# First setup of both ranges on VectorE in one piece, last root and three transfers on ScalarE, orders drawn anew

## What was changed

`steps`, `phases` and `radii` of both ranges become one piece on VectorE over 128 columns, fed by one transfer, and GpSimd keeps `fractions`, `drives` and the roots. ScalarE does one exponential and one sine over both ranges. For the last chunk only, ScalarE takes the inverse root as Ln and Exp in place of GpSimd, and issues three of the last eight transfers. The four orders are drawn anew; the diff shows parts of them, and its lines of the order lists are abridged.

```diff
-        exps = [a[:, W0:W0 + 2 * TC + H] for a in areas]
+        setup = wdn_flat[:, SPARE + W0 + 848 + H:SPARE + W0 + 848 + 2 * H + 12 * TC]
+        rates2 = setup[:, 0:2 * TC]
+        slopes, log_dt, sine, cosine, turn = (setup[:, H + 2 * TC * n:H + 2 * TC * (n + 1)] for n in range(1, 6))
+        sine_cosine = setup[:, H + 6 * TC:H + 10 * TC]
+        SENT = 5
...
         def dve_order(...):
             steps()
             phases()
-            angles(0)
             unpack(0)
             radii()
+            angles(0)
             scale(0, 0)
+            fractions()
             scale(0, 1)
-            fractions()
+            drives()
             lead(0)
-            drives()
             params(0)
             coefs(0)
-            scale(0, 2)
+            inverse()
             level(0, 0)
             level(0, 1)
             level(0, 2)
-            scale(0, 3)
+            scale(0, 2)
             level(1, 0)
             level(1, 1)
             level(1, 2)
+            scale(0, 3)
+            angles(1)
             unpack(1)
-            inverse()
+            lead(1)
             rows_(0)
             scale(1, 0)
             normalise(0)
-            scale(1, 1)
-            scale(1, 2)
-            unpack(2)
-            scale(1, 3)
             begins()
-            angles(1)
-            gates(0, 0)
-            lead(1)
             params(1)
             coefs(1)
...
-        def pool_order(steps, phases, radii, fractions, drives, root, output, down):
-            steps()
-            phases()
-            radii()
+        def pool_order(fractions, drives, root, output, down):
             fractions()
+            drives()
             root(0, 0)
-            drives()
             root(1, 0)
...
-            down(2)
...
         @block.sync
-            sp.dma_start(exps[0], ins["exps0"]).then_inc(set_in[0], 16)
+            sp.dma_start(setup[:, 0:H + 6 * TC], ins["exps"]).then_inc(exps_in, 16)
...
-                sp.dma_start(exps[1][:, 0:2 * TC], ins["exps1"]).then_inc(set_in[1], 16)
...
-                for s in range(NS):
-                    for b in range(B):
-                        t0, r0 = c * TC + s * SUB, 32 * s + SUB * b
-                        sp.dma_start(out[b, t0:t0 + SUB, :], htok[r0:r0 + SUB, c, :]).then_inc(f_out, 16)
+                for n in range(NS * B if c < NCH - 1 else SENT):
+                    sp.dma_start(*stored(c, n)).then_inc(f_out, 16)
...
             def phases():
-                dt, theta, u = exps[0][:, 0:TC], em, u1[:, 0:TC]
-                step(dve.tensor_tensor(theta, ai, dt, ALU.mult))
+                theta, t1, t2 = sine, cosine, turn
+                step(dve.tensor_tensor(theta, slopes, log_dt, ALU.mult))
...
-                dve.tensor_scalar(u, t2, TWO_PI_INV, None, ALU.mult).then_inc(a_u, 1)
+                dve.tensor_scalar(expw[1][1], t2[:, TC:], TWO_PI_INV, None, ALU.mult)
+                dve.tensor_scalar(u1[:, 0:TC], t2[:, 0:TC], TWO_PI_INV, None, ALU.mult).then_inc(a_u, 1)
...
             def radii():
+                step(dve.tensor_scalar(rates2, rates2, -1.0, None, ALU.mult))
+                step(dve.tensor_tensor(t1, rates2, log_dt, ALU.mult))
...
-                dve.tensor_scalar(one, em, 1.0, None, ALU.add).then_inc(a_one, 1)
+                dve.tensor_scalar(expw[1][2], em[:, TC:], 1.0, None, ALU.add)
+                dve.tensor_scalar(power[:, 0, 0:TC], em[:, 0:TC], 1.0, None, ALU.add).then_inc(a_one, 1)
...
             def fractions():          # GpSimd
-                pool.wait_ge(sin_out, 2)
-                pool.wait_ge(p_one, 1)
+                pool.wait_ge(set_in[1], 16)
+                pool.wait_ge(sin_out, 1)
+                pool.wait_ge(a_one, 1)
...
-            def sines(r):
+            def sines():
                 tables(SILU)
-                act.wait_ge((sin_in, p_sin)[r], 1)
-                a = cc[r][:, 6:8, :]
-                act.activation(a, a, ACT.Sin).then_inc(sin_out, 1)
+                act.wait_ge(sin_in, 1)
+                act.activation(sine_cosine, sine_cosine, ACT.Sin).then_inc(sin_out, 1)
...
             def down(c):              # VectorE
-                dve.wait_ge(n_yr, 2 * c + 2)
+                if c < NCH - 1:
+                    dve.wait_ge(n_yr, 2 * c + 2)
+                else:
+                    dve.wait_ge(f_rt, 1)
...
             def down(c):              # ScalarE
+                if c == NCH - 1:
+                    tables(EXPLN)
                 act.wait_ge(f_y, c + 1)
                 act.activation(junk, ps[:, 0, :], ACT.Square, accum_out=st[:, 12:13]).then_inc(f_sy, 1)
+                if c == NCH - 1:
+                    act.wait_ge(f_sy, c + 1)
+                    act.activation(st[:, 12:13], st[:, 12:13], ACT.Ln, scale=1.0 / C, bias=tiny[:, 5:6]).then_inc(f_ln, 1)
+                    act.wait_ge(f_ln, 1)
+                    act.activation(st[:, 13:14], st[:, 12:13], ACT.Exp, scale=-0.5).then_inc(f_rt, 1)
+
+            def send():
+                act.wait_ge(f_res, NCH)
+                for n in range(SENT, NS * B):
+                    act.dma_start(*stored(NCH - 1, n)).then_inc(f_out, 16)
```

More of the change, by code:

```diff
@@ L194, in program @@
         f_xn, f_xTp, f_xT, f_gu, f_sg, f_hid, f_y, f_sy, f_res, f_out = sems("f_", "xn xTp xT gu sg hid y sy res out")
+        f_ln, f_rt, exps_in = sem("f_ln"), sem("f_rt"), sem("exps_in")
         dve_done, pool_done = sem("dve_done"), sem("pool_done")
-        p_u, p_one, p_sin, p_den, p_inv, p_drive = sems("p_", "u one sin den inv drive")
+        p_den, p_inv, p_drive = sems("p_", "den inv drive")
         N_CONST, N_SET = 2, 2
@@ L244, in dve_order @@
             normalise(0)
-            scale(1, 1)
-            scale(1, 2)
-            unpack(2)
-            scale(1, 3)
             begins()
-            angles(1)
-            gates(0, 0)
-            lead(1)
             params(1)
             coefs(1)
-            gates(0, 1)
+            scale(1, 1)
             level(2, 0)
+            unpack(2)
+            scale(1, 2)
+            gates(0, 0)
             level(2, 1)
             level(2, 2)
-            angles(2)
+            gates(0, 1)
+            scale(1, 3)
             level(3, 0)
@@ L263, in dve_order @@
             expand(0, 0)
-            lead(2)
+            angles(2)
+            rows_(1)
             expand(0, 1)
             expand(0, 2)
-            rows_(1)
+            normalise(1)
+            params(2)
             relate(0, 0)
-            normalise(1)
+            scale(2, 0)
             factors(0, 1)
+            lead(2)
+            factors(0, 0)
+            residual(0, 0)
             relate(0, 1)
+            fade(0, 0)
             invert(0, 0)
-            scale(2, 0)
             invert(0, 1)
-            factors(0, 0)
+            invert(0, 2)
@@ L276, in dve_order @@
             relate(0, 2)
-            invert(0, 2)
-            unpack(3)
-            fade(0, 0)
             gates(1, 0)
             factors(0, 2)
-            residual(0, 0)
-            params(2)
+            coefs(2)
             scale(2, 1)
+            unpack(3)
+            advance(0, 0)
+            level(4, 0)
+            residual(0, 1)
             scale(2, 2)
-            advance(0, 0)
+            fade(0, 1)
+            take_(1, 0, 1)
+            take_(1, 0, 2)
+            advance(0, 1)
@@ L287, in dve_order @@
+            take_(1, 0, 3)
+            residual(0, 2)
             scale(2, 3)
-            fade(0, 1)
-            residual(0, 1)
-            take_(1, 0, 1)
             scale(3, 0)
+            fade(0, 2)
+            scale(3, 1)
+            level(4, 1)
+            advance(0, 2)
             gates(1, 1)
[L293 to L296, removed]
+            fade(0, 3)
+            residual(0, 3)
+            level(4, 2)
             scale(3, 2)
-            fade(0, 2)
@@ L299, in dve_order @@
[L299 to L307, removed]
+            scale(3, 3)
             output(0, 0)
             expand(1, 0)
+            advance(0, 3)
             level(5, 0)
-            expand(1, 1)
             level(5, 1)
             output(0, 1)
+            expand(1, 1)
+            output(0, 2)
+            unpack(4)
@@ L314, in dve_order @@
+            expand(1, 2)
+            level(5, 2)
+            attend(0)
+            relate(1, 0)
             take_(1, 1, 1)
[L315 to L318, removed]
+            relate(1, 1)
             take_(1, 1, 2)
-            relate(1, 1)
-            attend(0)
-            scale(3, 3)
+            rows_(2)
             take_(1, 1, 3)
-            rows_(2)
+            normalise(2)
             relate(1, 2)
+            hidden(0, 0)
@@ L326, in dve_order @@
+            factors(1, 1)
+            scale(4, 0)
+            residual(1, 0)
+            scale(4, 1)
             invert(1, 0)
[L327 to L330, removed]
             invert(1, 1)
-            hidden(0, 0)
+            hidden(0, 1)
             invert(1, 2)
-            residual(1, 0)
```

(224 more changed lines are left out.)

193 lines of the change are left out of this document (78 added, 115 removed).

## The program it belongs to

```python
# 1 tokens: 192 tokens, 64 modes each, 512 channels l
dtA = (-exp(inv_A_real) + 1j*A_imag) * exp(log_dt)
h = 2 * Re(sum_n C_n * (exp(dtA_n) - 1)/A_n * exp(dtA_n * l))
# 2 attention: gated delta rule over the tokens, 16 heads
x = layernorm(h); q,k,v = silu(causal_conv4(x @ W)); q,k = l2norm
S = S*exp(g) + k (v - k.S)*beta ; o = q.S
h = h + (rmsnorm(o) * silu(gate)) @ Wo
# 3 feed-forward, weights packed in 4 bits with float16 group scales
y = (silu(x2 @ Wg) * (x2 @ Wu)) @ Wd,  x2 = layernorm(h)
out = h + y / sqrt(mean(y*y) + 1e-6)
```

## Baseline

| | |
|---|---|
| time, median of 3 runs | 307.84 us (307.56 to 307.99) |
| profiled execution: its own time, its span | 307.15 us, 305.4 us |
| spans of the cores | 303.3 to 305.4 us |
| mean granted TensorE clock of the cores | 0.937 to 0.953 |
| busy, share of span | PE 67%, VectorE (DVE) 69%, ScalarE 42%, GpSimd (POOL) 22% |

### Profiler output for the unedited kernel

How to read it: one execution, slowest core, us unless ns; L and a number is a source line. 1 busy time by engine, 2 the same in 40 slices (tenths; PEclk the granted TensorE clock), 3 DMA queues, 4 the chain that set the end, 5 groups by cost and what they waited for, 6 DMA issues and landing times.

```text
span 305.4 us, 9093 instructions; the slowest of 8 cores (303.3 to 305.4 us)
## 1 busy us (share of the span) xinstructions
PE 205.6 (67%) x3760; PEld 169.1 (55%) x3760; DVE 209.4 (69%) x517; ACT 127.5 (42%) x295; POOL 68.0 (22%) x123
## 2 busy tenths in 40 slices
PE   0000011029967389779366999999999989999990
PEld 0000011019956279658136997676899777499840
DVE  4999997846799999998989885648599223311100
ACT  2995111026997826365413500247962215221100
POOL 0888889980000100004012000032100000100000
PEclk9999999999999859769786999999999999999997
DMA  6897011010000000100002005200100000010001
GB/s 134 174 294 202 26 39 41 0 45 8 2 2 0 3 2 3 52 6 4 2 3 52 2 2 101 61 7 0 37 2 0 4 5 4 0 28 9 2 0 34
DMA packets 7401, 10.63 MB, mean 35 GB/s; under 512 B 2240, under 2 KB 4160, under 8 KB 7360
## 3 DMA queue, kind: packets, MB, share of 16 engines
q1 hardware_dynamic: 7360, 10.05, 13.4%
HBM read 9.26 MB, written 0.79 MB: 33 GB/s over the span
## 4 chain that ended last, share of the span: by engine, by line
PE 53%; DVE 5%; ACT 3%; issue 2%; POOL 1%; POOLq 0%; DVEq 0%; ACTq 0%
PE ps L1887 29%; PE ps L2074 10%; PE ps L2040 4%; PE ps L2014 2%; PE ps L2030 1%; PE ps L1996 1%; PE ps L2005 1%; DVE cv L1201 1%; PE ps L1957 1%; PE ps L1882 1%; PE ps L2031 1%; ACT xm L1823 0%; ACT arena L1802 0%; PE ps L1987 0%; DVE tab L1134 0%
## 5 line engine op out<-in xcount | busy, mean ns | idle before, releaser
L1887 PEld LDWEIGHTS ps<-x2T_sg,wgu 128*128 128x128 f32 x528 | 64.3, 199 | 6.7 <-issue 4.5
L1887 PE MATMUL ps<-x2T_sg,wgu 128*128 128x128 f32 x528 | 66.9, 284 | 0.8 <-ACT x2T_sg L1829 0.7
L1902 PE MATMUL ps<-tab 128*32 128x32 f32 x384 | 5.4, 214 | 49.0 <-DVE tab L1134 49.0
L2074 PE MATMUL ps<-wdn,hid 128*128 128x512 f32 x66 | 32.3, 605 | 0.0
L1902 PEld LDWEIGHTS ps<-tab 128*32 128x32 f32 x384 | 4.6, 125 | 49.7 <-DVE tab L1134 49.3
L1557 ACT ACT_TABLE_LOAD x22 | 28.2, 1283 | 1.1 <-PEq L2086 0.7
L1887 PE MATMUL ps<-xT,wqkv 128*128 128x128 f32 x192 | 27.9, 308 | 0.9 <-ACT xT L1670 0.9
L1887 PEld LDWEIGHTS ps<-xT,wqkv 128*128 128x128 f32 x192 | 26.7, 222 | 2.8 <-issue 1.4
L1526 POOL TENSOR_TENSOR stat<-stat,consts 128x1 f32<-128x1 f32 x6 | 3.8, 637 | 106.5 <-DVE stat L1190 106.4
L1838 ACT ACTIVATE x2T_sg<-ps 128x256 f32<-128x256 f32 (+1 forms) x18 | 6.6, 366 | 43.9 <-PE ps L1887 43.9
L1392 DVE TENSOR_TENSOR hid<-x2T_sg,ps 128x256 f32<-128x256 f32 (+1 forms) x18 | 7.1, 396 | 24.2 <-ACT x2T_sg L1838 24.0
(11 more groups left out here) (269 smaller groups left out, 469.5 us busy)
## 6 DMA issues: line engine op xcount, KB each, us to landing
wqkv<-in_wqkv SPq DMA_DIRECT2D x1, 2048.0 KB, 10.6
code<-in_dnp SPq DMA_DIRECT2D x5, 256.0 KB, 3.2
code<-in_gup SPq DMA_DIRECT2D x6, 192.0 KB, 3.6
wg<-in_wg SPq DMA_DIRECT2D x1, 1024.0 KB, 16.8
wo<-in_wo SPq DMA_DIRECT2D x1, 1024.0 KB, 6.9
out<-htok SPq DMA_DIRECT2D x24, 32.0 KB, 1.7
x2T_sg<-in_gus SPq DMA_DIRECT2D x24, 24.0 KB, 3.1
drdi<-in_dns SPq DMA_DIRECT2D x3, 128.0 KB, 4.0
```

The costliest lines, as they stand in the source:

```text
L1887: i = pe.matmul(dst, left(k), right(k), start=(k == 0), stop=(k == n - 1))
L1902: i = pe.matmul(out_[:, col:col + NB], left, right, start=True, stop=True)
L2074: i = pe.matmul(ps[:, 0, :], hid[:, k, :], wdn[:, k, :], start=(k == 0), stop=(k == KF - 1))
```

## Expected

VectorE's small-instruction chains were taken to bound the kernel until about 157 us. 307.8 - 4.8 (front) - 1.6 (end) = 301.4 us, set at 301.8 us for possible loss in the new orders; range 298.5 to 306.0 us, 8 times in 10.

## Timing with the edit

The kernel now needs 3.5% less time.

The kernel after took 297.24 us (median of 4 runs, 296.80 to 297.95) against 307.91 us before in the same comparison: a ratio of 0.9653 (95% interval 0.9629 to 0.9677), 10.7 us less. The forecast was 301.8 us in 298.5 to 306.0 us: the direction was right, and the gain was larger than the range allowed. The profiled execution has a span of 295.4 us on its slowest core (before 305.4 us), and the eight spans lie between 292.8 and 295.4 us.

A forecast was written before the change was run, and what follows sets the result against it.

The forecast's parts named there:

- the term of the sum that the redrawn orders had: All engines' new orders: no gain counted; some of the front's gain may be lost, so 301.4 us became 301.8 us.
- What bounds the kernel: Until about 157 us, chains of small VectorE instructions set the time; PE's dense work behind keeps the gain to the end.
- The freed waits: VectorE's waits of 2.87 us for a denominator and 5.43 us before range 1's angles should go: 8.3 us.
- The price of the width: Setup on VectorE, 128 columns for 64: about 46 instructions at 0.06 to 0.07 us, and two more, cost 3.5 us.
- the 4.8 us forecast for it: Gain at the first attention output: 8.3 us of waits gone less 3.5 us for wider instructions, kept to the end.
- the first projection gains only about 2 us: Ahead of the first rows: some 6 us of angles, unpack and range 1's lead leave the first projection about 2 us.
- The strongest way to the other side: Removed waits return as waits for PE or ScalarE, wider instructions stay: 309.7 us; chance of slower 0.06.
- The end: Last transfers and root: two queues issuing side by side gain 1.3 us, the root on ScalarE 0.3 us.

## Afterwards

### Why the prediction was wrong in its size

The main cause of the measured 10.7 us is less idle time of VectorE ahead of the first attention output: 22.5 us before, 14.7 us after, with 134.4 us of work in both. That output is added 7.8 us earlier on the slowest core (156.93 to 149.16 us; 8.8 us in the medians of the cores), PE ends 8.1 us earlier, and the shorter end adds 1.8 us. Two causes share the idle time. With the setup moved alone it fell by 5.2 us (22.4 to 17.2, medians) and the kernel took 3.0 us less. With the orders redrawn as well it fell by 3.2 us more (to 14.0), 1.1 us less work stood ahead of the output, and the kernel took another 5.0 us less.

The step that failed is the term of the sum that the redrawn orders had: nothing, and 0.4 us held back for a loss in them. They gave 5.0 us.

- **What bounds the kernel.** It was said that the time follows VectorE up to the first attention output. It holds, as what comes behind did not change in length: from the first feed-forward product to the last square it takes 134.15 us on the slowest core before (163.50 to 297.65) and 133.90 us after (155.66 to 289.56). What is won ahead is kept to the end.
- **The freed waits.** It was said that GpSimd, free from about 20 us on, takes away 8.3 us of VectorE's waiting. With the setup moved alone, orders and end as before, the kernel came only 3.0 us down (ratio 0.9901, 0.9870 to 0.9932). GpSimd did start at 21.6 us, but from 27.5 us on it stood 24.9 us for a reciprocal that VectorE's old order had placed at 51.7 us; VectorE still waited 4.42 us ahead of the angles where it had waited 5.43. Each engine works its pieces in one order, so the root could not pass the waiting fractions. The Trainium skill, PSUM — Partial Sum Buffer, section "Engine vs sequencer instructions", says that the queues of ScalarE, VectorE and GpSimd are strict FIFO; the trace agrees, with a variance ready at 56.4 us and its root at 58.5 us behind GpSimd's remaining fractions. In the kernel after, whose order has the reciprocal at 34.3 us, both waits are gone.
- **The price of the width.** It was put at 3.5 us and measured 1.9 us (7.03 + 5.72 us against 5.96 + 4.89 us). The 0.06 to 0.07 us taken for each instruction holds for seven with two tensors (0.25 to 0.32 us each). Thirteen others with two cost 0.04 to 0.05 us more each, and those with one tensor, 17 of 44, cost 0.03 us more. The input also landed 1.0 us earlier, which was not in the sum. With the setup alone the first attention output came 4.1 us earlier, near the 4.8 us forecast for it, and that is in part luck: in place of 8.3 us of waits gone and 3.5 us of price, idle time fell by 5.2 us and work ahead grew by 0.8 us.
- **The orders.** They were counted at nothing but a small loss. With setup and orders new and the end old the ratio is 0.9738 (0.9706 to 0.9769), against 0.9901 with the setup alone: 5.0 us for the orders. The new orders put 1.4 us ahead of the first normalisation and win 5.6 us between it and the first attention output. It was said that the first projection gains only about 2 us, as more work stands ahead of it, and that came true: the first normalisation starts 1.8 us earlier than before (64.5 to 62.7 us). With the old setup the same orders cost 7.1 us (ratio 1.0231), as VectorE then waited 9.3 us for GpSimd, which still did the whole second setup. So setup and orders are one change, not two: the orders pay only on a GpSimd that is free.
- **What the orders do is shown as a whole only.** Two single moves in the old orders, the reciprocal and the drives earlier and then ScalarE's copies too, gave 0.9808 and 0.9848, and moved the first attention output by 0.1 and 0.5 us of 4.2. Of those 4.2 us, 3.2 us are less idle time, and 1.1 us is what is left of 4.3 us of VectorE's work moved behind that output, most of it convolution of the second chunk. Which of the moves saves the idle time stays open, as the orders of the four engines depend on each other and were not tried apart.
- **The strongest way to the other side** had the removed waits come back in the redrawn orders. In part they did. In the old orders with the copies early, the wait ahead of the angles (5.43 us before) was gone, and the one ahead of the coefficients had grown from 0.9 to 2.9 us. In the new ones VectorE waits 2.7 us for ScalarE and 1.6 us for PE where it did not before. But the sum of its idle time fell, and that way gave no slower kernel.
- **The end.** 1.6 us was forecast; from the last square to the last transfer issued it is 6.03 us before and 4.23 us after, 1.8 us. Alone it gave 1.3 us (0.7 to 1.9) in the time.

### What to carry to other kernels

When a kernel's engines work in fixed orders and one of them is nearly always busy, count that engine's busy and idle time up to the point from which the rest is dense. By arithmetic the two add up to the whole shift (here 7.8 us, all of it idle time), so no small wait or moved piece drops out, as they did from the sum over single waits. That tells where the time is, and the runs with one part changed tell why. Before freeing an engine, look at what it needs from others in the middle of its own work; a free engine that waits for a reciprocal placed 25 us later is not free. And new orders are not noise around a change: here they were worth 5.0 us with it and minus 7.1 us without it.

### What the runs showed of the hardware

VectorE and GpSimd slowed each other where both ran instructions with two inputs in SBUF. The same VectorE TENSOR_TENSOR over 128x256 took 0.42 us with GpSimd idle and 0.64 us beside GpSimd's drives, and GpSimd's TENSOR_TENSOR over 128x64 grew from 0.32 to 1.30 us as VectorE's table instructions beside it grew from 128x256 to 128x1024, as in these rows of the kernel after:

```profile
35.45 0.32 POOL L1452 TENSOR_TENSOR wdn<-wdn 128x64 f32<-128x64 f32 x1
...
40.89 1.30 POOL L1459 TENSOR_TENSOR wdn<-wdn 128x64 f32<-128x64 f32 x1
```

The Trainium skill, SBUF — State Buffer, section "SBUF: two separate sides", says that the two share one pair of ports, taken as an exclusive lock for a whole instruction, and that a VectorE instruction with two inputs in SBUF contends so with a GpSimd instruction that reads SBUF. The trace agrees in that both sides lost time, and in that GpSimd's 1.30 us are about the length of the VectorE instruction beside it (1.22 us). No run here tells a lock from ports that are shared by halves.

The first attention product, eight matmuls of 128x512, took 5.81 us before at a granted clock of 0.63, right after PE had been idle for 5.18 us, and 3.67 us after at a granted clock of 1.00, after 0.59 us of idle time. Windows over the product, first before, then after:

```profile
151.08:156.93 5.85, 5.85 (x19) 2.30 (x23) 4.91 (x9) 2.23 (x6) 0.00 (x0) 0.63 0.00 0
```

```profile
143.65:149.16 5.51, 5.51 (x142) 3.28 (x143) 4.52 (x5) 2.06 (x4) 0.00 (x0) 1.00 0.01 3
```

Full clock is 2.4 GHz; a mean of 0.63 is a mix of it with 1.2 GHz. At most 0.84 us of those 2.1 us are in the result: before, VectorE waited that long for the product, and after it comes to the row that adds it 1.84 us behind the product's end (147.32 us) without having waited.

ScalarE issues a transfer in 0.44 us (three in 1.33 us), the same as the sync queue (five in 2.17 us), and the two run side by side. Its two activations over 128x1 took 0.29 and 0.20 us.
